# A three-part decoder layer on eight cores: attention outputs of 12 batches rearranged by DMA through device memory, and the first pass of the scores in 128x32 tiles

## The chip, the cores and the metric

One Trainium2 chip, all eight cores. Each core works on 16 of 128 batches with a copy of all weights, and no core waits for another. The metric is device time in microseconds (us) of the slowest core, lower is better.

## What is computed

A decoder layer on `x` of 128 x 128 x 256, in float32. B = 128 batches, S = 128 tokens, H = 256, 16 heads of 16.

```python
# self attention, key j >= query i
qkv = x @ w_qkv + b_qkv;  q, k, v = heads of qkv
scores = einsum('bhid,bhjd->bhij', q, k) * 0.25;  scores = where(j >= i, scores, -inf)
x = layernorm(x + (softmax(scores) @ v) @ w_out + b_out)
# cross attention: queries x, keys and values ctx, |i - j| <= 64
x = layernorm(x + (softmax(masked scores) @ ctx) @ W_proj.T + b_proj)
# 8 experts of width 64, the best 2 of each token
x = layernorm(x + sum over the 2 experts of w_e * (silu(x @ Wu_e) * (x @ Wv_e)) @ Wo_e)
```

## The kernel before

**Order of the work.** Each core has 16 batches k of 128 tokens. The program has no loop over stages. Five tables, `SYNC_PLAN`, `TENSOR_PLAN`, `SCALAR_PLAN`, `VECTOR_PLAN` and `GPSIMD_PLAN`, give every step of every batch a turn, a number, and `timetable` (line 244) sorts an engine's steps by it. Each engine then issues its steps in that order and waits on semaphores where it needs another engine. So steps of several batches lie mixed on each engine, and a step that waits holds up all behind it on its engine. The index i is 0 for self attention and 1 for cross attention, and u = 0 to 3 are units of four heads.

**Stacks.** Scores need more precision than one bf16 product gives. Each of q, k, x1 and ctx is split into three bf16 parts (by ACT, DVE and POOL), and DMAs (`stack_pair`, line 445; `stack_x1`) copy them into stacks of 96 rows, six terms a head, so that one bf16 matmul of 99 rows sums six products and the coarse mask. All go through SyncE's queue (SP), except those of k, which ACT issues.

**First pass.** `scores_of` (line 607) computes the scores of a unit with queries on the partitions: 4 matmuls of 128x128 into one of two banks `bank_s`. `fine_mask` (line 627) adds the mask at the edge with 4 matmuls in tiles of 128x32, one for each 32 partitions. DVE takes the row maxima (`maximum`, line 949). Once DVE has, PE may fill that bank again. POOL splits the maxima in two, PE transposes them (`max_transpose`), ACT copies them out and SP puts them into the stacks as two more rows (`stack_max1`, `stack_max2`).

**Second pass.** `scores_T` computes the scores with keys on the partitions, less the maxima; ACT exponentiates (line 871), POOL masks, and `weigh` (line 660) multiplies with the values in four 128x32 tiles. `bank_o` then holds, for head a of unit u, 16 output rows and one row of sums in partitions 32a to 32a+16, with tokens along the columns.

**From there to the projection**, the place of the change: ACT copies `bank_o` to `o_sb` (`sums_out`, line 874); PE transposes it back with 4 transposes (`tokens`, line 674), so that tokens are on partitions; DVE takes the reciprocal of 16 sums a token and multiplies (`normalise`, line 957); PE transposes twice (`att_transpose`, line 681); ACT copies to `attT` (`att_out`, line 880); and `project` (line 690) multiplies with `w_out` or `W_proj`. `o_sb` is one buffer, `att` and `attT` are one for each attention. Then follow residual and layer norm on DVE with a reciprocal root on POOL, and the experts.

**Opening.** Before the first scores, PE runs matmuls on zeros (`warm`, two of 128x512 at each turn), which compute nothing that is used.

## Time and profile before

| | us |
|---|---|
| median of 3 runs | 353.16 (351.38 to 354.40) |
| profiled execution, its own time | 354.41 |
| its span, core 0 (slowest) | 352.6 |
| spans of the other cores | 344.4 to 350.4 |
| TensorE (PE) busy, core 0 | 329.4 (93%) |
| VectorE (DVE) busy | 266.5 (76%) |
| GpSimd (POOL) busy | 240.7 (68%) |
| ScalarE (ACT) busy | 191.0 (54%) |
| moved by DMA | 39.89 MB, mean 113 GB/s |

The span runs from the first to the last instruction of a core. Busy is the union of an engine's instructions. Those of PE are pipelined and overlap, so the time that a matmul takes from its neighbours is read from the distance between starts in the timeline, and not from its duration. PEld is PE's loading of weights. An f32 matmul appears as two records, a bf16 matmul and a transpose as one. PEclk is the granted clock, 1.00 for 2.4 GHz and 0.50 for 1.2 GHz.

### The profile page before, as it was taken

What the parts mean: (1) busy time and instruction counts of PE and PEld (TensorE: products, weight loads), DVE (VectorE), ACT (ScalarE), POOL (GpSimd) and SP (SyncE); (2) the same over time, 40 slices, a digit from 0 to 9 for tenths busy, and PEclk for the clock granted to TensorE, in tenths of its full rate; (3) what the DMA queues carried; (4) which work ended last, traced back from release to release, by engine and by line L of the source; (5) the groups of instructions that cost most, each with busy time, mean ns of one, the idle gap of its engine ahead of it and who ended that gap; (6) DMA issues with size and microseconds to landing.
All of it is one profiled execution on the core that took longest, in us unless ns stands there. A gap on an engine that the chain in (4) does not pass through costs nothing.

```text
span 352.6 us, 10600 instructions; the slowest of 8 cores (344.4 to 352.6 us)
## 1 busy us (share of the span) xinstructions
PE 329.4 (93%) x3752; PEld 262.3 (74%) x3752; DVE 266.5 (76%) x621; ACT 191.0 (54%) x457; POOL 240.7 (68%) x456
## 2 busy tenths in 40 slices
PE   8758889799989999999999999999999999999993
PEld 3545767588767788788788888888887878778772
DVE  4965865588768877799786888877788777895674
ACT  2412562766835865655655756455565667446320
POOL 4431985788866997588786878778668776758321
PEclk9985969899999999999999999999999999999999
DMA  5897867564495307532547355042421231101001
GB/s 150 236 233 170 201 176 203 132 177 113 106 212 149 98 4 189 157 93 47 144 132 191 98 165 137 19 127 59 126 76 43 60 94 47 45 5 47 2 15 45
DMA packets 48541, 39.89 MB, mean 113 GB/s; under 512 B 6889, under 2 KB 45929, under 8 KB 48489
## 3 DMA queue, kind: packets, MB, share of 16 engines
q1 hardware_dynamic: 41577, 32.92, 36.3%
q10 hardware_dynamic: 6912, 6.29, 7.1%
q8 instruction: 30, 0.49, 0.6%
q14 instruction: 22, 0.18, 0.2%
HBM read 11.67 MB, written 2.10 MB: 39 GB/s over the span
## 4 chain that ended last, share of the span: by engine, by line
PE 67%; DMA 7%; issue 7%; POOL 6%; SPq 5%; DVE 4%; ACT 3%; ACTq 1%; POOLq 0%; DVEq 0%
PE bank_l L734 10%; PE bank_s L623 8%; PE bank_t L655 7%; PE bank_o L669 6%; PE bank_l L753 6%; PE bank_s L697 4%; PE bank_l L589 4%; PE bank_s L634 4%; PE bank_o L678 4%; PE bank_l L697 3%; DMA stack_q<-part_q 2%; DMA stack_k<-part_k 2%; PE bank_x L685 2%; PE bank_l L602 2%; SPq L449 2%
## 5 line engine op out<-in xcount | busy, mean ns | idle before, releaser
L953 DVE TENSOR_REDUCE negmax<-bank_s 128x4 f32<-128x512 f32 x128 | 85.5, 683 | 23.6 <-PE bank_s L634 21.0
L871 ACT ACTIVATE probs<-bank_t 128x512 f32<-128x512 f32 x128 | 74.8, 597 | 30.6 <-PE bank_o L669 14.8
L1139 POOL TENSOR_SCALAR_AFFINE_SELECT probs<-probs 128x512 f32<-128x512 f32 x64 | 41.9, 664 | 8.1 <-ACT probs L871 7.6
L669 PE MATMUL bank_o<-probs,val 128*32 128x128 f32 x1024 | 40.9, 277 | 0.9 <-POOL probs L1139 0.9
L1144 POOL TENSOR_SCALAR_AFFINE_SELECT probs<-probs 128x256 f32<-128x256 f32 x64 | 28.8, 450 | 17.3 <-ACT probs L871 17.2
L1160 POOL TENSOR_SCALAR vareps<-meanvar 128x1 f32<-128x1 f32 x48 | 12.1, 253 | 34.6 <-DVE meanvar L993 33.9
L623 PE MATMUL bank_s<-stack_k,stack_q 99*128 99x128 bf16 x256 | 26.3, 237 | 7.3 <-DMA stack_k<-part_k 6.5
L753 PE MATMUL bank_l<-wo_sb,hid 128*128 128x256 f32 x128 | 31.2, 386 | 0.7 <-ACT hid L919 0.7
L589 PE MATMUL bank_l<-xT_hl,wqkv_hl 128*128 128x256 f32 x192 | 30.8, 303 | 1.1 <-POOL xT_hl L1183 0.6
L1163 POOL TENSOR_TENSOR rstd<-vareps,mhalf 128x1 f32<-128x1 f32 x48 | 28.2, 587 | 4.0
L669 PEld LDWEIGHTS bank_o<-probs,val 128*32 128x32 f32 x1024 | 25.0, 110 | 5.2 <-issue 2.0
L1146 POOL TENSOR_SCALAR_AFFINE_SELECT probs<-probs 128x256 f32<-128x256 f32 x64 | 28.6, 447 | 0.0
L589 PEld LDWEIGHTS bank_l<-xT_hl,wqkv_hl 128*128 128x128 f32 x192 | 26.0, 201 | 3.5 <-issue 1.9
L623 PEld LDWEIGHTS bank_s<-stack_k,stack_q 99*128 99x128 bf16 x256 | 17.8, 106 | 12.5 <-issue 10.9
L734 PE MATMUL bank_l<-wu_hl,x2T_hl 128*128 128x512 f32 x96 | 26.3, 409 | 0.2 <-DVE z L985 0.2
L753 PEld LDWEIGHTS bank_l<-wo_sb,hid 128*128 128x128 f32 x128 | 23.1, 190 | 4.4 <-ACT hid L919 1.1
L734 PE MATMUL bank_l<-wv_hl,x2T_hl 128*128 128x512 f32 x96 | 26.2, 408 | 0.0
L634 PE MATMUL bank_s<-mask_sb,ident_b 128*32 128x128 bf16 x512 | 26.2, 230 | 0.0
L655 PE MATMUL bank_t<-stack_q,stack_k 101*128 101x128 bf16 x256 | 24.7, 228 | 0.0
L655 PE MATMUL bank_t<-stack_x,stack_ctx 101*128 101x128 bf16 x256 | 23.1, 220 | 1.0 <-DMA stack_x<-negmax_T 1.0
L623 PE MATMUL bank_s<-stack_ctx,stack_x 99*128 99x128 bf16 x256 | 23.3, 219 | 0.5 <-DMA stack_x<-part_x 0.5
L1008 DVE TENSOR_SCALAR x<-z,meanvar,rstd 128x256 f32<-128x256 f32 x32 | 18.6, 584 | 4.6 <-POOL rstd L1163 4.3
(102 smaller groups left out, 761.9 us busy)
## 6 DMA issues: line engine op xcount, KB each, us to landing
stack_q<-part_q SPq DMA_DIRECT2D x48, 128.0 KB, 3.4
stack_k<-part_k ACTq DMA_DIRECT2D x48, 128.0 KB, 3.5
stack_ctx<-part_ctx SPq DMA_DIRECT2D x48, 128.0 KB, 3.0
stack_x<-part_x SPq DMA_DIRECT2D x96, 64.0 KB, 2.1
ctxT_sb<-in_ctxT SPq DMA_DIRECT2D x8, 256.0 KB, 3.4
xT_sb<-in_xT SPq DMA_DIRECT2D x8, 256.0 KB, 3.2
xtok_sb<-in_x SPq DMA_DIRECT2D x8, 256.0 KB, 3.4
ctxtok_sb<-in_ctx_tok SPq DMA_DIRECT2D x8, 256.0 KB, 3.0
```

Of the source, the lines that this page charges most:

```text
L589: mm = pe.matmul(bank_l[b][:, t * 2 * P:(t + 1) * 2 * P], wqkv_hl[:, wp, c, (2 * b + t) * P:(2 * b + t + 1) * P], xT_hl[:, ring, xp, c, :] ...
L623: pe.matmul(bank[:, a * P:(a + 1) * P], stacked_rows(q, slice(0, KS), k, h), stacked_rows(kk, slice(0, KS), k, h), start=True, stop=False, ...
L634: mm = pe.matmul(bank[rows].rearrange("p (a n) -> p a n", a=HPU)[:, :, c:c + MB], ident_b[:, rows], mask_sb[:, i, None, :].broadcast_to([P ...
L655: mm = pe.matmul(bank_t[u % 2][:, a * P:(a + 1) * P], stacked_rows(kk, slice(0, KS + 2), k, h), stacked_rows(q, slice(0, KS + 2), k, h), s ...
L669: mm = pe.matmul(bank_o[VW * a:VW * a + VW, u * P:(u + 1) * P], val[:, k % 4, HPU * u + a, :], probs[:, u, a, :], start=True, stop=True, t ...
L734: mm = pe.matmul(bank_l[n][:], x2T_hl[:, k % 2, xp, c, :], (wu_hl, wv_hl)[n][:, wp, c, :], start=(m == 0), stop=(m == len(PRODUCTS) - 1))
L753: mm = pe.matmul(bank_l[0][:, 0:D], hid[:, k % 2, f, :], wo_sb[:, f, :], start=(f == 0), stop=(f == FT - 1))
L871: act.activation(probs[:, u].rearrange("p a n -> p (a n)"), bank_t[u % 2][:], ACT.Exp, scale=SCALE).then_inc(exped[i], 1)
L953: dve.tensor_reduce(negmax[i][:, HPU * u:HPU * (u + 1)], bank_s[u % 2][:].rearrange("p (a n) -> p a n", a=HPU), AX_X, ALU.max, negate=True ...
L1139: pool.affine_select(out=pr, in_=pr, compare_op=ALU.is_ge, fill=0.0, base=0, pattern=[[0, HPU], [-1, P]], channel_multiplier=1).then_inc(m ...
L1144: pool.affine_select(out=hi, in_=hi, compare_op=ALU.is_ge, fill=0.0, base=0, pattern=[[0, HPU], [-1, W]], channel_multiplier=1)
L1146: pool.affine_select(out=lo, in_=lo, compare_op=ALU.is_ge, fill=0.0, base=W, pattern=[[0, HPU], [1, W]], channel_multiplier=-1).then_inc(m ...
```

## The change

**Outputs by DMA.** In batches 2 to 13 (`BY_DMA`) of both attentions `tokens`, `att_transpose` and `att_out` go. After `sums_out`, SP writes `o_sb` to device memory (`spill`) and reads it back twice (`gather`): the 16 output rows of each head into `attT`, packed without gaps, and the row of sums into `att`, repeated 16 times, so that it lies in the same shape. DVE takes the reciprocal of all 128x256 sums and multiplies in `attT`. `project` reads that. The rows of `w_out`, `W_proj` and the bias of v are loaded in the order that this packing has; batches 0, 1, 14 and 15 (`BY_PE`) still go through PE, with the product written in that order.

**First pass in tiles.** `scores_of` computes each head by 4 matmuls in 128x32 tiles, one for each 32 queries, in place of one of 128x128. The number of score matmuls goes from 512 to 2048.

**Also:** SP issues the first part of the stacks of k instead of ACT; `w_out` and its biases are loaded ahead of the first stacks; there are 31 turns of `warm` and not 18; `bank_o` is free after `sums_out`, and no more after `normalise`, in the 12 batches; and all five tables are new.

```diff
+    BY_PE = (0, 1, NB - 2, NB - 1)
+    BY_DMA = tuple(k for k in range(NB) if k not in BY_PE)
...
+        spill_o = [nc.dram_tensor(f"spill_o{i}", (2, 2, P, KT * P), F32) for i in (1, 2)]
...
+            def spill(i, k):
+                n = before(BY_DMA, k)
+                sp.wait_ge(o_out[i], k + 1)
+                wait(sp, gathered[i], 32 * (n - 1))
+                sp.dma_start(spill_o[i].ap()[n % 2].rearrange("g p n -> p g n"),
+                             o_sb[:].rearrange("p (g u) n -> p g (u n)", g=2)).then_inc(spilled[i], 16)
+
+            def gather(i, k):
+                n = before(BY_DMA, k)
+                sp.wait_ge(spilled[i], 16 * (n + 1))
+                wait(sp, proj_psum[i], k)
+                rows = spill_o[i].ap()[n % 2].rearrange("g (a v) n -> (g a) v n", v=VW)
+                sp.dma_start(attT[i][:].rearrange("p t n -> p (t n)"), rows[:, 0:HD]).then_inc(gathered[i], 16)
+                sp.dma_start(att[i][:].rearrange("p h d -> p (h d)"),
+                             rows[:, HD:HD + 1].broadcast_to([2 * HPU, HD, KT * P])).then_inc(gathered[i], 16)
...
                 for a in range(HPU):
                     h = HPU * u + a
-                    pe.matmul(bank[:, a * P:(a + 1) * P], stacked_rows(q, slice(0, KS), k, h),
-                              stacked_rows(kk, slice(0, KS), k, h), start=True, stop=False, skip_group_check=True)
+                    for r in range(P // MB):
+                        rows = slice(MB * r, MB * (r + 1))
+                        pe.matmul(bank[rows, a * P:(a + 1) * P], stacked_rows(q, slice(0, KS), k, h)[:, rows],
+                                  stacked_rows(kk, slice(0, KS), k, h), start=True, stop=False,
+                                  tile_position=(0, MB * r), skip_group_check=True)
...
-                pe.wait_ge(attT_out[i], k + 1)
+                if k in BY_PE:
+                    pe.wait_ge(attT_out[i], before(BY_PE, k) + 1)
+                else:
+                    pe.wait_ge(normed[i], k + 1)
...
+                if k in BY_DMA:
+                    dve.wait_ge(gathered[i], 32 * (before(BY_DMA, k) + 1))
+                    num, den = attT[i][:].rearrange("p t n -> p (t n)"), att[i][:].rearrange("p h d -> p (h d)")
+                    dve.reciprocal(den, den).then_inc(recip_done[i], 1)
+                    dve.wait_ge(recip_done[i], k + 1)
+                    dve.tensor_tensor(num, num, den, ALU.mult).then_inc(normed[i], 1)
+                    return
...
-    ("stack_k", 0): (30, 69, 204, 326, 517, 784, 1129, 1411),
...
+    ("spill", 0): (None, None, 321, 401, 445, 555, 677, 825, 965, 1123, 1309, 1402, 1548, 1625, None, None),
+    ("gather", 0): (None, None, 355, 435, 527, 622, 707, 853, 995, 1161, 1339, 1465, 1595, 1674, None, None),
```

The first scores on PE before, batch 0, with full width and tile taking turns (`bank_s` written by L623 is a unit's scores, by L634 its mask; `maxed1` tells that DVE has read the bank):

```order
L623 MATMUL bank_s<-stack_k,stack_q 128x128 [waits maxed1]
L623 MATMUL bank_s<-stack_k,stack_q 128x128 x3
L634 MATMUL bank_s<-mask_sb,ident_b 32x4x32 x4
L623 MATMUL bank_s<-stack_k,stack_q 128x128 [waits maxed1]
L623 MATMUL bank_s<-stack_k,stack_q 128x128 x3
L634 MATMUL bank_s<-mask_sb,ident_b 32x4x32 x4
```

The same place after, where scores and mask both are in tiles of 32:

```order
L672 MATMUL bank_s<-stack_k,stack_q 32x128 [waits maxed1]
L672 MATMUL bank_s<-stack_k,stack_q 32x128 x15
L684 MATMUL bank_s<-mask_sb,ident_b 32x4x32 x4
L672 MATMUL bank_s<-stack_k,stack_q 32x128 [waits maxed1]
L672 MATMUL bank_s<-stack_k,stack_q 32x128 x15
L684 MATMUL bank_s<-mask_sb,ident_b 32x4x32 x4
```

There each unit has 16 score matmuls for 4, and no change of tile size between scores and mask.

DVE before, at the normalisation of batch 4 of self attention (L962, L965) with the maxima around it (L953):

```order
L962 RECIPROCAL rden<-bank_o 128x16 [waits normed1,tok_psum1]
L965 TENSOR_TENSOR att<-bank_o,rden 128x256 [waits attT_psum1,recip_done1]
L953 TENSOR_REDUCE negmax<-bank_s 128x4 [waits scores2] x2
L953 TENSOR_REDUCE negmax<-bank_s 128x4 [waits scores1]
L985 TENSOR_TENSOR z<-bank_l,x 128x32x8 [waits x1b_ready,proj_psum2]
L989 BN_STATS stats<-z 128x6 [waits summed2]
L993 BN_AGGR meanvar<-stats 128x2 [waits stats_out2]
```

And after, at the same normalisation (L1018, L1020):

```order
L1009 TENSOR_REDUCE negmax<-bank_s 128x4 [waits max_lo2,scores2]
L1009 TENSOR_REDUCE negmax<-bank_s 128x4 [waits scores2]
L1074 TENSOR_SCALAR x<-z,meanvar,rstd 128x256 [waits rstd_out2]
L1009 TENSOR_REDUCE negmax<-bank_s 128x4 [waits scores2]
L1018 RECIPROCAL att<-att 128x256 [waits gathered1]
L1020 TENSOR_TENSOR attT<-attT,att 128x256 [waits recip_done1]
L1009 TENSOR_REDUCE negmax<-bank_s 128x4 [waits scores2]
L1083 MAX top<-bank_x 128x8 [waits logit_psum]
```

The reciprocal has 16 times the elements, waits for the gathers in place of PE's transposes, and stands between the maxima of cross attention.

SP before, at the stacks of q of batches 6 and 7 (L449 and L506 are stacked terms, L512 maxima):

```order
L449 DMA stack_q<-part_q 16x8x512 [waits part2_q,scoresT1]
L449 DMA stack_q<-part_q 16x8x512
L506 DMA stack_x<-part_x 16x8x256 [waits part1_x1]
L506 DMA stack_x<-part_x 16x8x256 x2
L512 DMA stack_x<-negmax_T 2x16x128 [waits maxT_out2]
L506 DMA stack_x<-part_x 16x8x256 [waits part2_x1]
L506 DMA stack_x<-part_x 16x8x256
L506 DMA stack_x<-part_x 16x8x256 [waits part3_x1]
L449 DMA stack_q<-part_q 16x8x512 [waits part3_q,scoresT1]
```

And after, where the first spill and gather (L543, L552, L553) lie among them:

```order
L529 DMA stack_x<-part_x 16x8x256 x2
L543 DMA spill_o<-o_sb 128x2x256 [waits o_out1]
L529 DMA stack_x<-part_x 16x8x256 [waits part2_x1]
L529 DMA stack_x<-part_x 16x8x256
L535 DMA stack_q<-negmax_T 2x16x128 [waits maxT_out1,scoresT1]
L467 DMA stack_q<-part_q 16x8x512 [waits qk_head,scoresT1]
L467 DMA stack_q<-part_q 16x8x512 x2
L552 DMA attT<-spill_o 128x1x256 [waits proj_psum1,spilled1]
L553 DMA att<-spill_o 128x1x256
L529 DMA stack_x<-part_x 16x8x256 [waits part3_x1]
L467 DMA stack_k<-part_k 16x8x512 [waits qk_head,scoresT1]
```

The gather stands six transfers behind its spill, and a term of x1, the maxima and k's stack are queued around the two.

## Rows read from the trace of the kernel before

**Rows 1.** The page: the span, busy time of the engines, PE in 40 slices

```profile
span 352.6 us, 10600 instructions; the slowest of 8 cores (344.4 to 352.6 us)
PE 329.4 (93%) x3752; PEld 262.3 (74%) x3752; DVE 266.5 (76%) x621; ACT 191.0 (54%) x457; POOL 240.7 (68%) x456
PE   8758889799989999999999999999999999999993
```

**Rows 2.** Busy time by stretch, core 0; columns in the first line

```profile
core 0: us, PE busy (x) PEld busy (x) DVE busy (x) ACT busy (x) POOL busy (x), PEclk, DMA share, GB/s
65.00:325.00 260.00, 256.68 (x3209) 209.09 (x3210) 206.83 (x510) 158.83 (x385) 199.48 (x398) 0.99 0.39 102
22.00:27.00 5.00, 0.41 (x2) 0.00 (x0) 1.43 (x2) 0.84 (x2) 0.00 (x0) 0.97 1.13 237
27.00:34.00 7.00, 6.64 (x52) 4.18 (x52) 4.24 (x7) 1.35 (x3) 1.69 (x3) 0.50 0.90 195
```

**Rows 3.** Waits of PE, whole span: us in total, times, longest

```profile
PE bank_s L623 <- DMA stack_k<-part_k: 6.5, 2, 4.8
PE bank_x L685 <- DVE rest_x L1057: 2.0, 1, 2.0
PE bank_t L655 <- DMA stack_x<-negmax_T: 1.0, 1, 1.0
```

**Rows 4.** Span and mean granted clock of two cores

```profile
core 0: 352.6 us, clock 0.964
core 2: 344.4 us, clock 0.985
```

**Rows 5.** Timeline of PE, 185 to 190 us: start, us, line, names, tile, shape

```profile
185.91 0.39 PE L623 MATMUL bank_s<-stack_ctx,stack_x 99*128 99x128 bf16 x4
186.14 0.39 PE L655 MATMUL bank_t<-stack_q,stack_k 101*128 101x128 bf16 x4
...
186.68 0.30 PE L634 MATMUL bank_s<-mask_sb,ident_b 128*32 128x128 bf16 x8
186.91 0.98 PE L602 MATMUL bank_l<-wqkv_hl,xT_hl 128*128 128x256 f32 x6
187.72 0.38 PE L713 MATMUL bank_x<-ident_f,x 128*128 128x128 f32 x2
187.94 0.39 PE L655 MATMUL bank_t<-stack_q,stack_k 101*128 101x128 bf16 x4
188.16 0.39 PE L623 MATMUL bank_s<-stack_ctx,stack_x 99*128 99x128 bf16 x4
188.48 0.24 PE L634 MATMUL bank_s<-mask_sb,ident_b 128*32 128x128 bf16 x4
188.55 0.39 PE L669 MATMUL bank_o<-probs,val 128*32 128x128 f32 x8
188.87 0.61 PE L721 MATMUL bank_x<-gatew_sb,x2T 128*128 128x8 f32 x4
```

**Rows 6.** Groups of PE, the transposes of o_sb: busy us, mean ns, idle before

```profile
L678 PE MATMUL bank_o<-ident_f,o_sb 128*128 128x128 f32 x128 | 20.2, 281 | 0.4 <-ACT o_sb L878 0.3
```

**Rows 7.** Groups of DVE by shape, same columns

```profile
L953 DVE TENSOR_REDUCE negmax<-bank_s 128x4 f32<-128x512 f32 x128 | 85.5, 683 | 23.6 <-PE bank_s L634 21.0 <-POOL negmax_hl L1155 1.4
...
L965 DVE TENSOR_TENSOR att<-bank_o,rden 128x256 f32<-128x256 f32 x32 | 13.6, 424 | 1.1
...
L962 DVE RECIPROCAL rden<-bank_o 128x16 f32<-128x16 f32 x32 | 7.9, 248 | 6.1 <-PE bank_o L678 6.0
...
L1017 DVE MAX8 top<-bank_x 128x8 f32<-128x8 f32 x16 | 2.6, 164 | 5.0 <-PE bank_x L721 5.0
```

**Rows 8.** DMA issues: names, count, KB each, median us to landing

```profile
xT_sb<-in_xT SPq DMA_DIRECT2D x8, 256.0 KB, 3.2
...
out<-y_sb SPq DMA_DIRECT2D x16, 128.0 KB, 1.8
```

**Rows 9.** Timeline of SyncE's queue, one run of issues

```profile
144.19 3.79 SPq L449 DMA_DIRECT2D stack_q<-part_q  x6
```

399 lines of the change are left out of this document (215 added, 184 removed), and 10 rows, old and new, of tables (SCALAR_PLAN, SYNC_PLAN).

## Prediction

> **What bounds the kernel now.** I read the page first [rows 1]: TensorE (PE) is busy 93% of the span, VectorE (DVE) 76%, and the PE row of the 40 slices stands at 9 almost throughout from a quarter of the span on. Then the stretches [rows 2]: from 65 to 325 us PE is busy 256.7 of 260 us, DVE 206.8, ScalarE (ACT) 158.8, GpSimd (POOL) 199.5. The waits of PE [rows 3] hold nothing large there: two for stacked keys and one of 2.0 us lie in the opening, and after it none is over 1.0 us. So between 65 and 325 us PE's own work sets the pace, and DVE is the next engine, with 53 us idle. The opening is another matter. From 22 to 27 us PE is busy 0.4 of 5 us (it waits for a transfer of stacked keys [rows 3]), and from 27 to 34 us the granted clock is 0.50, the lower level of 1.2 GHz [rows 2]. That costs by core: core 2 with a mean clock of 0.985 takes 344.4 us, core 0 with 0.964 takes 352.6, and the slowest core is the time [rows 4].
>
> **Transposes removed.** In 12 batches and both attentions, 4 transposes of `o_sb` and 2 of `att` go, 24 x 6 = 144. Two transposes before another step take 187.94 - 187.72 = 0.22 us from start to start [rows 5], 0.11 each (the mean of 281 ns [rows 6] is a latency and overlaps). 144 x 0.11 = 15.8 us leave PE, all of it work that nothing else hides.
>
> **Scores in 128x32 tiles.** One unit was 4 matmuls and becomes 16. Before: 186.14 - 185.91 = 0.23 us a unit [rows 5]. After: if four column tiles run side by side, four matmuls last as long as one did. Two rows bound that. Eight fine-mask matmuls in bf16 tiles, 186.68 to 186.91, are 0.23 us with a change of tile size at the end (about 0.10, below), so 0.065 for four [rows 5]: 0.26 us a unit, +0.03 x 128 = 4 us. Eight f32 tile matmuls take 188.87 - 188.55 - 0.10 = 0.22 us, 0.11 for four: were that the rate at which tile matmuls can be supplied, a unit took 0.44 us, +27 us over 128 units. The low end is a group at the old step of 0.055, 0.22 a unit, 1 us less than now. The bf16 row is nearer and also starts from a change of size, so I take +1 us.
> A rule weighs against this part. The Trainium skill ("TensorE: Matmul & The Clock Gate", Part 1) has an issue floor of about 25 ns between matmul starts however small they are. By it a unit of 16 would be 0.40 us and the change would add 22 us. The trace disagrees for tiles: four fine masks run from 188.48 to 188.55, where the floor asks 0.10 [rows 5]. A longer series is not in this trace, so it stays a rival.
>
> **Changes of tile size.** Scores of full width followed by a fine mask in tiles need 188.48 - 188.16 = 0.32 us, not 0.23 [rows 5]: a change costs about 0.10. With scores and mask in one size that pair is free, but what stood before the scores now pays. By the order of instructions there are 220 changes before and 208 after: -1.2 us.
>
> So PE loses 15.8 + 1.2 - 1 = 16 us of work in the stretch, and needs about 244 of its 260.
>
> **The division on DVE.** Before: RECIPROCAL of 128x16 at 248 ns and a product at 424 [rows 7]. After, in the 24 cases, the sums arrive repeated over 16 rows, and RECIPROCAL runs over 128x256. The product stays (about 0.42). The trace has no reciprocal of 256, so bound it. TENSOR_REDUCE of 512 elements takes 683 ns and MAX8 of 8 takes 164 [rows 7]: 1.03 ns an element on about 156. A reciprocal of 16 at that rate would be 172, and it is 248. If the 76 ns more are fixed, 256 elements take 248 + 240 x 1.03 = 0.50 us (+6 us over 24). If the excess goes with the elements, one costs (248 - 156) / 16 = 5.75 ns and 256 take 1.63 us, +1.38 each, 33 us over 24. If all 248 ns went with the elements it would be 4.0 us, +89 us. I take 1.63, since the row of 16 elements less the constant of the other rows gives it.
> The Trainium skill ("VectorE: DVE Perf Modes", on the eight ALU slices) says that a reciprocal is an iterated division with a repeat count of 8. If that means eight clocks of its 0.96 GHz an element, 256 elements would take about 2.3 us, 49 us over 24. By that rule the time would come near 364, which is case B below. The row of 16 agrees with a price by the element, but speaks for less than eight clocks.
>
> So DVE goes from 206.8 to 240 us in the stretch and passes PE. This is the step that decides: PE gets its 16 us, and DVE has only 20 of its 53 idle us left if the stretch stays at 260. PE, the bound of today, is served at nearly every moment because DVE has slack. DVE sits in the middle of the chain, with two banks of scores ahead of it, and in each batch the maxima queue behind the two long reciprocals. I give it a use of 0.94: 240 / 0.94 = 255, so -5 us. (0.99, as PE's busy share is now, gives 243; 0.90 gives 267.)
>
> **Transfers and their queue.** Each of the 24 cases adds a spill of 256 KB and two gathers of 128 KB. A 256 KB load lands in 3.2 us and a 128 KB store in 1.8 [rows 8]; with three issues of 0.6 the way is 3.2 + 1.8 + 1.8 = 6.8 us, where three short PE and ACT steps stood. It is hidden while other batches fill PE and DVE. What it can cost: `o_sb` is one buffer, held about 4 us longer each time, and the next `sums_out` on ACT waits for it, with exponentials behind. Moved bytes rise by 12.6 MB in 260 us, 48 GB/s on 102, the DMA share from 0.39 to about 0.57 [rows 2]: room in the mean, bursts in places. SyncE's queue issues six transfers in 3.79 us [rows 9], 0.63 each. By the order it has 290 and gets 389 (24 spills, 48 gathers, 24 parts of k taken over from ACT, 3 for split constants), in the middle 24.5 a batch: 15.4 us of some 19. Behind a spill or gather that waits stand stacked terms and maxima, which PE needs. I put +2 us on this; the bounds are 0 and the 12 batches x 1 us that a missed landing could give. ACT loses 24 copies and 24 issues, off the path (101 us idle).
>
> **Opening.** 26 more warm matmuls, 24 of them ahead of the first scores. They fill 24 x 0.21 = 5 us of the idle 22 to 27 us, so they cost nothing, and the clock should not fall there. Core 0's clock loss is 0.036 x 353 = 12.7 us, core 2's 5.2 [rows 4]. Bounds: 0 (other idle spots make it fall anyway) and -8 us. `w_out` and its bias are loaded ahead of the first stacks: up to +1.5 us. I take -3.
>
> **Sum.** -5 + 2 - 3 = -6 us. The profiled execution took 354.4 us (span 352.6), 1.2 above the median of 353.16. 354.4 - 6 = 348.4, and on the median's footing 347.2. I predict 348.
>
> **Rivals.**
> *A: the reciprocal is cheap* (0.50 us). DVE stays at 213 us, PE remains the bound, 16 us x 0.95 come off, with the opening -3 and +1 for transfers: 353 - 17 = 336. For it: only 16 elements were ever timed, a fixed start is possible. Against: no other DVE row has such a constant.
> *B: slower, by the division on DVE.* One mechanism: each reciprocal holds the in-order DVE so long that the maxima behind it come late and PE stands still. DVE's limit is reached when 206.8 + 24 x (r - 0.25) exceeds 0.94 x 265, that is r above 2.0 us, counted with the gain of the opening. At r = 2.4 us, a third of the way from 1.63 to the upper bound: 258 / 0.94 = 275, +15 + 2 - 3: 367. At r = 1.63 and a use of 0.90: 267, +7 + 2 - 3: 359. I name the middle, 363.
> *C: the supply of tile matmuls* at the f32 rate: 244 + 27 = 271 us for PE, +11 + 2 - 3: about 363. For it: no row shows more than eight small bf16 tiles in a series. Against: those eight. The floor of 25 ns on that page of the Trainium skill would make it 358.
> *D: SyncE's queue* decides, one us lost in each of 12 batches beyond the forecast: 359.
>
> **Chances.** A change within 1% (349.6 to 356.7) can hardly be told from none here. Forecast, DVE takes over and the time falls a little: 0.46, own range 340 to 356. A 0.27, B 0.17, C 0.05, D 0.05. The forecast's 0.46 splits into 0.19 faster by over 1%, 0.20 within, 0.07 slower. With A all faster and B, C, D nearly all slower: faster 0.46, same 0.22, slower 0.32. The range goes from 333 (A with some more) to 362 (into B and D).
>
> **What would show it.** The mean of RECIPROCAL 128x256 decides: 1.6 us is the forecast, 0.5 is A, above 2.0 is B. With the forecast, DVE's busy share from 100 to 300 us rises from 0.8 to over 0.9, and PE shows idle time released by the maxima (`negmax`). Sixteen tile matmuls should start within 0.22 to 0.26 us before the next step; 0.40 or more is C. Opening: granted clock 1.0 from 22 to 34 us on most cores. D would be PE waiting for stacked terms or maxima rows with SyncE issuing without a pause. The prediction is wrong if PE is still busy over 97% of the middle, or if DVE is not and PE waits on transfers.

## The result and the profile after

| | before | after |
|---|---|---|
| median, us | 353.3 (351.4 to 354.4) | 382.0 (379.5 to 382.3) |
| ratio | 1 | 1.079, 95% [1.076, 1.083] |
| span of the profiled execution, us | 352.6, core 0 | 380.5, core 1 |
| PE busy / DVE busy, 100 to 300 us | 197.1 / 159.3 | 175.9 / 175.6 |

Now and then a run is slower, at a lower granted clock: the ratios leave such runs out, the medians are over all runs.

The change costs 28.7 us where a gain of about 5 was forecast, and the time lies 20 us above the range. First the page after, beside [rows 1]: the span, the busy times, PE, DVE and the granted clock in 40 slices, and the chain that ended last.

```profile
span 380.5 us, 13435 instructions; the slowest of 8 cores (368.6 to 380.5 us)
PE 329.2 (87%) x5170; PEld 255.2 (67%) x5170; DVE 301.0 (79%) x621; ACT 184.6 (49%) x433; POOL 238.1 (63%) x456
PE   8798798879988798979888998969888978999993
DVE  5598667338986798999979898967999667988664
PEclk9969999687999899999998999969999999999999
PE 30%; DVE 22%; SPq 18%; DMA 12%; issue 9%; POOL 5%; ACT 2%; POOLq 0%; ACTq 0%; DVEq 0%
```

The row of nines that PE had is gone. No engine has one now. The chain that ended last, which lay on PE for 67% of the span before, is on PE for 30%: it goes from PE to DVE, to SyncE's queue, to a landing and back. The stretches, beside [rows 2]:

```profile
core 1: us, PE busy (x) PEld busy (x) DVE busy (x) ACT busy (x) POOL busy (x), PEclk, DMA share, GB/s
22.00:27.00 5.00, 5.00 (x24) 4.27 (x23) 4.91 (x5) 1.72 (x4) 2.15 (x1) 0.65 0.76 157
27.00:34.00 7.00, 5.61 (x141) 3.94 (x140) 5.78 (x10) 1.98 (x4) 1.06 (x3) 1.00 0.71 197
65.00:345.00 280.00, 245.32 (x4259) 192.80 (x4256) 232.76 (x480) 144.09 (x341) 187.26 (x380) 0.95 0.51 140
```

PE is busy 245.3 of 280 us. That is near the forecast's 244, but it is not the same work: this stretch holds 1732 of the 2048 score matmuls (108 of 128 units), where 65 to 325 us held 448 of 512 before (112 units). Over the whole span PE is busy 329.2 us against 329.4, so the 16 us of work that were to go do not show here. DVE is busy 232.8 of 280, a share of 0.83; the forecast needed 0.94. Over the whole span it has 301.0 us against 266.5, 34.5 more, where 33 were forecast.

The mean clock of 0.95 is new too. The granted clock is 0.50 from 127.9 to 131.0, from 206.5 to 209.7 and from 312.3 to 315.5 us, and shortly before, PE had stood idle for 2.0, 1.6 and 2.0 us in one piece. So it comes with the idle time, and costs in turn. By core, beside [rows 4]:

```profile
core 0: 368.6 us, clock 0.986
core 1: 380.5 us, clock 0.946
```

Core 0 has about the clock that core 2 had before (0.985), and takes 368.6 us against 344.4. By that pair, 24.2 of the 28.7 us are there at an equal mean clock; that is an estimate, as the two cores work on different batches.

The waits of PE, beside [rows 3] (us in total, times, longest):

```profile
PE bank_l L750 <- DVE attT L1020: 9.3, 8, 2.3
PE bank_s L750 <- DVE negmax L1009: 5.1, 5, 1.7
PE bank_s L672 <- DMA stack_x<-part_x: 4.1, 2, 2.5
PE bank_t L705 <- DMA stack_q<-negmax_T: 3.6, 3, 3.0
```

Line 750 is the projection. It now waits for DVE's product (line 1020), which before stood behind two PE steps. The second row is another kind of wait. The projection of self attention writes into one of the `bank_s` (`take`, which waits for `maxed`), so DVE must first have taken the maximum of the scores that lie there, and this maximum stands behind the reciprocal and the product in DVE's order. One of the five cases, DVE and then PE:

```profile
161.96 1.10 DVE L1020 TENSOR_TENSOR attT<-attT,att 128x256 f32<-128x256 f32 x1
162.98 1.27 DVE L1009 TENSOR_REDUCE negmax<-bank_s 128x4 f32<-128x512 f32 x2
164.40 0.89 PE L750 MATMUL bank_s<-wout_sb,attT 128*128 128x256 f32 x3 [1.68 <-DVE negmax L1009]
```

The product ends at 163.06, the second maximum at 164.25, and the projection starts 0.15 us later. So PE waits on both: 9.3 us until the product has ended (and 0.9 more in one case with a `bank_s`), 5.1 until a maximum behind it has. The groups of DVE that answer to [rows 7]:

```profile
L1009 DVE TENSOR_REDUCE negmax<-bank_s 128x4 f32<-128x512 f32 x128 | 85.0, 681 | 21.9 <-PE bank_s L684 20.6 <-POOL negmax_hl L1221 0.9
L1018 DVE RECIPROCAL att<-att 128x256 f32<-128x256 f32 x24 | 41.9, 1744 | 8.2 <-DMA att<-spill_o 8.2
...
L1020 DVE TENSOR_TENSOR attT<-attT,att 128x256 f32<-128x256 f32 x24 | 13.7, 573 | 0.8
```

The reciprocal takes 1.74 us, forecast 1.63. So the deciding number of the prediction was nearly right and the time was wrong all the same. One case of the first kind shows how that goes. DVE from 146.7 us, then PE, then SyncE's queue:

```profile
146.73 1.25 DVE L1009 TENSOR_REDUCE negmax<-bank_s 128x4 f32<-128x512 f32 x2
149.53 1.75 DVE L1018 RECIPROCAL att<-att 128x256 f32<-128x256 f32 x1 [1.56 <-DMA att<-spill_o]
151.32 0.42 DVE L1020 TENSOR_TENSOR attT<-attT,att 128x256 f32<-128x256 f32 x1
```

```profile
149.89 0.40 PE L672 MATMUL bank_s<-stack_ctx,stack_x 99*32 99x128 bf16 x16
150.12 0.23 PE L684 MATMUL bank_s<-mask_sb,ident_b 128*32 128x128 bf16 x4
150.28 0.40 PE L705 MATMUL bank_t<-stack_x,stack_ctx 101*128 101x128 bf16 x4
151.80 0.48 PE L750 MATMUL bank_l<-wproj_sb,attT 128*128 128x256 f32 x1 [1.13 <-DVE attT L1020]
```

```profile
144.82 0.65 SPq L552 DMA_DIRECT2D attT<-spill_o  x1
145.51 0.59 SPq L553 DMA_DIRECT2D att<-spill_o  x1
```

The second gather is issued until 146.10 and DVE starts its reciprocal at 149.53: 3.4 us of landing, 1.56 of which DVE stands still. Then 1.75 + 0.42, and PE, out of other work at 150.7, stands 1.13 us. Both engines idle in turn on one chain, and that chain is what a busy share of 0.83 on one and 0.88 on the other looks like. The first two PE rows answer rival C: 16 tile matmuls last 150.12 - 149.89 = 0.23 us to the next step, as forecast, and not 0.40 or 0.44.

### The profile page after: what moved, and what is told of

It reads as the page before. It is cut to its first block, busy times and chain, and to the rows that moved or that the text cites. A ratio compares the mean times of both kernels' runs of the same rounds, so it can differ in the third digit from the quotient of the medians.

```text
span 380.5 us, 13435 instructions; the slowest of 8 cores (368.6 to 380.5 us)
## 1 busy us (share of the span) xinstructions
PE 329.2 (87%) x5170; PEld 255.2 (67%) x5170; DVE 301.0 (79%) x621; ACT 184.6 (49%) x433; POOL 238.1 (63%) x456
## 4 chain that ended last, share of the span: by engine, by line
PE 30%; DVE 22%; SPq 18%; DMA 12%; issue 9%; POOL 5%; ACT 2%; POOLq 0%; ACTq 0%; DVEq 0%
DVE att L1018 8%; DMA att<-spill_o 6%; SPq L467 6%; DVE negmax L1009 5%; SPq L529 5%; PE bank_l L787 4%; PE bank_t L705 4%; PE bank_s L672 4%; PE bank_o L719 3%; PE bank_l L806 3%; PE bank_s L750 2%; PE bank_l L750 2%; DMA stack_x<-part_x 2%; DMA xT_sb<-in_xT 2%; SPq L515 2%
## 5 line engine op out<-in xcount | busy, mean ns | idle before, releaser
L924 ACT ACTIVATE probs<-bank_t 128x512 f32<-128x512 f32 x128 | 74.6, 598 | 41.1 <-PE bank_t L705 26.3
L1205 POOL TENSOR_SCALAR_AFFINE_SELECT probs<-probs 128x512 f32<-128x512 f32 x64 | 43.5, 692 | 17.8 <-ACT probs L924 17.7
L719 PE MATMUL bank_o<-probs,val 128*32 128x128 f32 x1024 | 49.0, 291 | 1.4 <-POOL probs L1205 1.4
L1018 DVE RECIPROCAL att<-att 128x256 f32<-128x256 f32 x24 | 41.9, 1744 | 8.2 <-DMA att<-spill_o 8.2
L1226 POOL TENSOR_SCALAR vareps<-meanvar 128x1 f32<-128x1 f32 x48 | 11.5, 239 | 41.9 <-DVE meanvar L1059 41.6
L1210 POOL TENSOR_SCALAR_AFFINE_SELECT probs<-probs 128x256 f32<-128x256 f32 x64 | 28.1, 439 | 12.8 <-ACT probs L924 12.5
L684 PE MATMUL bank_s<-mask_sb,ident_b 128*32 128x128 bf16 x512 | 30.1, 228 | 1.1 <-issue 1.1
L672 PE MATMUL bank_s<-stack_ctx,stack_x 99*32 99x128 bf16 x1024 | 25.0, 225 | 5.9 <-DMA stack_x<-part_x 4.1
L750 PE MATMUL bank_l<-wproj_sb,attT 128*128 128x256 f32 x64 | 19.3, 428 | 11.8 <-DVE attT L1020 9.3
L1212 POOL TENSOR_SCALAR_AFFINE_SELECT probs<-probs 128x256 f32<-128x256 f32 x64 | 28.1, 440 | 0.0
L672 PE MATMUL bank_s<-stack_k,stack_q 99*32 99x128 bf16 x1024 | 26.5, 230 | 1.9 <-DVE negmax L1009 1.3
L636 PEld LDWEIGHTS bank_l<-xT_hl,wqkv_hl 128*128 128x128 f32 x192 | 26.9, 206 | 1.7 <-issue 0.7
L672 PEld LDWEIGHTS bank_s<-stack_ctx,stack_x 99*32 99x32 bf16 x1024 | 18.0, 99 | 11.2 <-DMA stack_x<-part_x 5.2
```

The source lines that it names most:

```text
L636: mm = pe.matmul(bank_l[b][:, t * 2 * P:(t + 1) * 2 * P], wqkv_hl[:, wp, c, (2 * b + t) * P:(2 * b + t + 1) * P], xT_hl[:, ring, xp, c, :] ...
L672: pe.matmul(bank[rows, a * P:(a + 1) * P], stacked_rows(q, slice(0, KS), k, h)[:, rows], stacked_rows(kk, slice(0, KS), k, h), start=True, ...
L684: mm = pe.matmul(bank[rows].rearrange("p (a n) -> p a n", a=HPU)[:, :, c:c + MB], ident_b[:, rows], mask_sb[:, i, None, :].broadcast_to([P ...
L719: mm = pe.matmul(bank_o[VW * a:VW * a + VW, u * P:(u + 1) * P], val[:, k % 4, HPU * u + a, :], probs[:, u, a, :], start=True, stop=True, t ...
L750: mm = pe.matmul(bank[:, 0:D], attT[i][:, t, :], w[:, t, :], start=(t == 0), stop=(t == KT - 1))
L924: act.activation(probs[:, u].rearrange("p a n -> p (a n)"), bank_t[u % 2][:], ACT.Exp, scale=SCALE).then_inc(exped[i], 1)
```

## The experiments

Times are medians, ratios to the kernel before in the same session. E1 to E3 and the changed kernel form a square: with and without the division, with and without the transfers.

**E1 to E3, the square.** E1 puts a product in the reciprocal's place; E2 takes the transfers out, and with them the wait of the copy into `o_sb` for the spill; E3 does both. The results leave out the division or the reordering in 12 batches.

```diff
-                    dve.reciprocal(den, den).then_inc(recip_done[i], 1)
+                    dve.tensor_scalar(den, den, 1.0, None, ALU.mult).then_inc(recip_done[i], 1)
```
```diff
-    ("spill", 0): (None, None, 321, 401, 445, 555, 677, 825, 965, 1123, 1309, 1402, 1548, 1625, None, None),
-    ("gather", 0): (None, None, 355, 435, 527, 622, 707, 853, 995, 1161, 1339, 1465, 1595, 1674, None, None),
...
-                        used["o_sb"] = spilled[i], 16 * (before(BY_DMA, k) + 1)
+                        used.pop("o_sb", None)
...
-                    dve.wait_ge(gathered[i], 32 * (before(BY_DMA, k) + 1))
+                    dve.wait_ge(o_out[i], k + 1)
+                    wait(dve, proj_psum[i], k)
```

> The changed kernel, with the 24 reciprocals of 128x256 replaced by a product with 1.0 of the same shape; the division by the sums is left out in 12 batches, all else stays. The changed kernel takes 382 us, the one before 353. Theory (the long reciprocal, 1.74 us each, holds the in-order VectorE, whose maxima PE waits for): most of the loss goes, 343 to 355 us, and the waits of PE for negmax and attT shrink from 5 and 9 us to near nothing. Rival 'transfers' (the latency of spill and gather, or SyncE's queue of 389 issues): 370 us or more, since all transfers stay. Rival 'order' (the new tables themselves place the work badly): 365 to 375, only the DVE work saved beside it.

> The changed kernel without its 24 spills and 48 gathers: the normalisation waits for the copy of bank_o instead and works on what attT and att hold from earlier batches, so the reordering of 12 batches is left out; the long reciprocals stay. Theory (long reciprocal): still 368 to 380 us. Rival 'transfers': 345 to 355 us. Both in equal parts: about 365.

> Both edits at once: no spills and gathers, and no division in 12 batches (reordering and division left out there). What stays of the change is 144 transposes fewer, first-pass scores in 128x32 tiles, the longer warm-up and the new tables. Theory: 332 to 342 us, the 16 us of PE work now come through. Rival 'order' or 'tiles' (the tables or the tile matmuls cost time by themselves): 350 us or more. If the two effects add, the differences of the two single edits to the changed kernel sum to this one's; if they hide behind one another, this one gains more than the sum.

| us (ratio, 95%) | transfers | no transfers |
|---|---|---|
| long reciprocal | 382.0 (1.079 [1.076, 1.083]) | E2 364.2 (1.031 [1.026, 1.037]) |
| cheap product | E1 367.4 (1.040 [1.034, 1.046]) | E3 345.6 (0.977 [0.971, 0.983]) |

The division costs 14.6 us with transfers and 18.6 without, the transfers 17.8 and 21.8. Neither theory alone stands: E1 was expected at 343 to 355 by the first and above 370 by the second, and lies between, where the rival 'order' had it (365 to 375). E3 rules that rival out: without both, the changed kernel is 7.7 us faster than the one before, so tables and tiles are not the loss. The two costs add up, nearly. E3 is still 3.6 us above the range it was given (332 to 342). Busy times of the same 200 us in E1, E2 and E3:

```profile
100.00:300.00 200.00, 180.29 (x3238) 143.01 (x3237) 158.56 (x374) 110.80 (x263) 147.30 (x293) 0.98 0.56 153
```
```profile
100.00:300.00 200.00, 182.66 (x3246) 144.24 (x3244) 185.37 (x384) 114.33 (x271) 149.95 (x304) 0.99 0.39 104
```
```profile
100.00:300.00 200.00, 194.52 (x3492) 154.73 (x3481) 177.89 (x421) 120.17 (x286) 161.79 (x321) 1.00 0.40 108
```

Row 1 (E1) is the one to look at: DVE is busy only 158.6 of 200 us, no more than before the change, and PE idles 20 us all the same. So a busier DVE is not needed for a loss: waiting is enough. PE's largest waits there are 9.0 us for stacks of x1 and 4.4 for the product. In E2, with the long reciprocal and no transfers, the projection waits 5.0 us for a maximum and 4.2 for the product; in E3, with neither, no wait for the product or a maximum is left there that reaches 1 us.

**E4 and E6, the tiles.** E4 is the kernel before with 128x32 first-pass scores and nothing else; E6 the changed kernel without them.

```diff
-                    pe.matmul(bank[:, a * P:(a + 1) * P], stacked_rows(q, slice(0, KS), k, h),
-                              stacked_rows(kk, slice(0, KS), k, h), start=True, stop=False, skip_group_check=True)
+                    for r in range(P // MB):
+                        rows = slice(MB * r, MB * (r + 1))
+                        pe.matmul(bank[rows, a * P:(a + 1) * P], stacked_rows(q, slice(0, KS), k, h)[:, rows],
+                                  stacked_rows(kk, slice(0, KS), k, h), start=True, stop=False,
+                                  tile_position=(0, MB * r), skip_group_check=True)
```

> The kernel before with nothing but the first-pass scores in 128x32 tiles (its own tables and warm-up). Forecast of the prediction: no more than 1 us of PE either way, 352 to 355 us, perhaps 1 us less by fewer changes of tile size. Rival C (tile matmuls are supplied at the f32 rate, 0.44 us for 16): up to 27 us more, 375 to 380. A floor of 25 ns a matmul: about 373.

> The changed kernel with its first pass of scores undone to 128x128 (4 matmuls a unit), its tables and all else kept. The tiles alone cost 12 us on the kernel before. If the tile matmuls themselves cost that wherever they stand: 370 us. Theory: a unit of 16 takes 0.234 us to the next step, as one of 4 did, and what cost 12 us there was that its order has some 60 more changes of tile size; the tables of the changed kernel put tile work side by side, so full width brings the changes back there: 382 to 388 us, no faster than the changed kernel.

E4 took 365.4 us (1.029 [1.021, 1.037]), 10 to 12 more than the kernel before, where 2 at most were expected. E6 took 379.6 (1.075 [1.070, 1.079]), below the 382 to 388 expected, so in the changed kernel the tiles cost nothing or up to 2 us. In E4's timeline of PE:

```profile
170.22 0.41 PE L625 MATMUL bank_s<-stack_ctx,stack_x 99*32 99x128 bf16 x16
170.56 0.40 PE L658 MATMUL bank_t<-stack_x,stack_ctx 101*128 101x128 bf16 x4
170.88 0.24 PE L637 MATMUL bank_s<-mask_sb,ident_b 128*32 128x128 bf16 x4
170.95 0.40 PE L625 MATMUL bank_s<-stack_ctx,stack_x 99*32 99x128 bf16 x16
171.28 0.91 PE L700 MATMUL bank_l<-wproj_sb,attT 128*128 128x256 f32 x3
```

Sixteen tiles followed by full width take 170.56 - 170.22 = 0.34 us. Of these 0.23 are the tiles (150.12 - 149.89 above) and 0.11 the change of size. In the old order many scores stand between full-width steps, so they now pay a change on each side: counted over the whole trace there are 288 changes for 220, at 0.10 us each 7 us more of PE's work. The other 3 to 5 are idle time or a lower clock, which no run settled. In the changed tables it is the other way round: there are 208 changes with tiles and 340 in E6 without them. By 0.10 us each E6 has 13 us more of PE's work, and it is no slower. So what E6 shows is that PE's work does not set the time of the changed kernel; what tiles are worth in its order it can't show. An edit like this can't be priced apart from the order it stands in, nor where its engine is not the limit.

**E5 and E13, reciprocals nobody waits for.** The kernel before with 24 more reciprocals, whole at the head of the normalisation (E5) or in four parts, one there and three at later steps of the batch (E13). The edit shown is E5's.

```diff
+                if 2 <= k < NB - 2:
+                    dve.reciprocal(scratch[i][:], ones[:])
                 dve.wait_ge(recip_done[i], k + 1)
```

> The kernel before, with 24 more reciprocals of 128x256 on VectorE, at the head of the normalisation in batches 2 to 13 and on data nobody waits for; everything else stays. They add 24 x 1.74 = 42 us of work to an engine that is busy 207 of 260 us. Theory (so far, from the four runs: the division costs 15 to 18 us in the changed kernel, because the in-order engine stands in the middle of every batch's chain): 366 to 374 us, with the waits of PE for negmax up. If VectorE could use its idle time as the prediction took it (use 0.94): 248 / 0.94 = 264 against 260, so 355 to 359. If only the sum of the two engines' slack mattered and nothing were lost: 353.

> The kernel of e5 (373.5 us, +21 on the kernel before) with each of its 24 reciprocals of 128x256 cut into four of 128x64, behind the normalisation, the residual, the statistics and the layer norm of the same batch. The engine's added work stays at 24 x 1.7 us or a little more (4 x 0.43). Theory 'hold' (one instruction of 1.7 us makes the maxima late): 358 to 365. Theory 'sum of work' (what counts is that VectorE has 42 us more in a chain that has little slack, however it is cut): 371 to 377.

E5: 373.5 us (1.060 [1.056, 1.064]). E13: 361.5 us (1.026 [1.021, 1.030]). E13's 128x64 takes 526 ns, so it adds 50.5 us of DVE work against 40.7, and is 12 us faster. DVE and PE in E5 and in E13:

```profile
100.00:300.00 200.00, 184.49 (x2272) 148.56 (x2270) 174.46 (x386) 112.18 (x273) 140.14 (x281) 1.00 0.38 98
```
```profile
100.00:300.00 200.00, 192.81 (x2373) 156.10 (x2373) 178.21 (x461) 118.56 (x289) 147.96 (x296) 1.00 0.39 103
```

This is the cleanest answer to the failed step. E13 has DVE busier than the changed kernel (178 against 176 of 200 us), and PE is busy 193 where it is 176 there. The sum of DVE's work does not set the time; where the work stands does. I read E13 as "one instruction of 1.7 us makes the maxima late". E13 moved three quarters behind the product too, though, so it fits "the product is late" just as well. The trace of E5 tells which it was there. PE's largest wait, and one case of it, DVE and then PE:

```profile
PE bank_o L671 <- issue: 7.4, 8, 1.3
```
```profile
151.58 0.36 DVE L970 TENSOR_TENSOR att<-bank_o,rden 128x256 f32<-128x256 f32 x1
152.05 0.43 PE L671 MATMUL bank_o<-probs,val 128*32 128x128 f32 x8 [1.08 <-issue]
```

Line 671 is `weigh`, which fills `bank_o` for the next batch, and in the kernel before `bank_o` is free only after the product (line 970). The profile names no releaser, but PE starts 0.11 us after the product ends, and the same holds in all six of these waits that last 0.9 us or more. In E13 this row is down to 0.8 us, once. In E5 waits that a maximum ended come to 4.4 us, in E13 to 3.5. So what E13 wins back is in the main a product that no longer holds `bank_o`, and hardly an earlier maximum. The changed kernel has no such hold in its 12 batches (`bank_o` is free after the copy), so the price of E5 can't be carried over to it.

**E15, quarters in the changed kernel.** The same result, the reciprocal in four parts with another step of DVE let in after each.

```diff
-                    dve.reciprocal(den, den).then_inc(recip_done[i], 1)
+                    for n in range(4):
+                        part = den[:, 64 * n:64 * (n + 1)]
+                        pieces.append(lambda part=part: dve.reciprocal(part, part).then_inc(recip_done[i], 1))
...
```

> The changed kernel with each reciprocal of 128x256 cut into four of 128x64, and one other step of VectorE (a maximum, a residual, a step of the gate) let in after each, as far as there is room until the projection is due; then the product. It is the same result. VectorE's work rises by some 10 us (526 ns a piece, from e13). Theory 'hold' (12 of the 21 us of e5 went when the reciprocal was cut): 370 to 376. Rival (in the changed kernel the product, which the projection waits for, comes later by as much as the maxima come earlier): 380 to 385.

It took 398.1 us (1.122 [1.116, 1.127]): 16 us slower, where 6 to 12 faster were expected, and above the rival's 380 to 385 too. The waits of PE:

```profile
PE bank_l L750 <- DVE attT L1024: 21.8, 11, 3.4
PE bank_s L750 <- DVE attT L1024: 11.9, 8, 2.3
PE bank_s L672 <- DMA stack_x<-part_x: 5.4, 2, 4.7
```

The quarters take 49.2 us of DVE where the whole reciprocals took 41.9. The maxima were let in earlier and the product came later. The 5.1 us that the projection waited for a maximum are gone, and its wait for the product went from 10.2 (9.3 + 0.9) to 33.7 us. So "one long instruction holds the maxima" is the smaller part in this kernel, and the way to `attT` is what counts: copy, spill, gather, reciprocal, product, against the turn of the projection.

E16 has E15's quarters, the old warm-up, first-pass scores of full width and spills issued by ScalarE. Expected were 361 to 370 us if the gains added, 370 to 376 if they hid behind one another. It took 399.3 us (1.125 [1.121, 1.130]), no better than E15: beside the late product the three other edits give nothing.

**E9, E14 and E8, what of the transfers costs.** E9 keeps every transfer but sends the gathers to spare buffers, each behind the one before, and the normalisation waits for the copy alone; E14 is E9 with an eighth of the columns in each transfer; E8 is the changed kernel with spills issued by ScalarE. E9 and E14 leave the reordering out of the result. The cuts show a line of E9 and the added lines of E8.

```diff
-                sp.dma_start(attT[i][:].rearrange("p t n -> p (t n)"), rows[:, 0:HD]).then_inc(gathered[i], 16)
...
+                sp.dma_start(spare_T[i][:].rearrange("p t n -> p (t n)"), rows[:, 0:HD]).then_inc(gathered[i], 16)
```
```diff
+                    if k in BY_DMA:
+                        act.wait_ge(o_out[i], k + 1)
+                        wait(act, gathered[i], 32 * (n - 1))
+                        act.dma_start(spill_o[i].ap()[n % 2].rearrange("g p n -> p g n"),
+                                      o_sb[:].rearrange("p (g u) n -> p g (u n)", g=2)).then_inc(spilled[i], 16)
```

> The changed kernel with all its spills and gathers, but the gathers go to spare buffers and the normalisation waits for the copy of bank_o instead, so the reordering is left out of the result of 12 batches and no engine waits for a gather. It has the queue, the bytes and the longer hold of o_sb of the changed kernel (382 us) and the dependences of e2 (364 us). Theory 'latency' (the wait of the in-order VectorE and of the projection for the gathered data is what transfers cost): 364 to 369. Theory 'queue and bytes' (SyncE's issues, the held o_sb, the DMA share of 0.51): 378 to 382.

> The kernel of e9 (372 us: all spills and gathers, none waited for by the normalisation; reordering left out) with each transfer cut to an eighth of its columns. The number of issues, SyncE's waits and the order stay, 12.6 MB of traffic become 1.6. Without transfers it is 364 us (e2). Theory 'issues' (72 more issues of 0.6 us on SyncE and what waits in its queue): 370 to 373. Theory 'bytes' (the DMA engines are shared with the stacks): 364 to 367.

> The changed kernel with its 24 spills issued by ScalarE right behind the copy that they store, instead of by SyncE; the gathers stay on SyncE. The transfers cost 18 to 21 us in the changed kernel. Theory 'queue' (SyncE has 389 issues of 0.6 us, and one behind another delays the stacks and the spills): 374 to 379, since the spill starts at once and SyncE loses 24 x 0.6 us and its waits for the copies. Theory 'latency' (VectorE stands before the gathered sums): the spill starts earlier by the 1 to 2 us that it now waits in the queue, 376 to 380. No effect: 382; and if ScalarE's 24 issues delay its exponentials: up to 385.

E9: 372.3 us (1.053 [1.047, 1.059]). E14: 366.4 (1.040 [1.035, 1.045]). E8: 379.6 (1.078 [1.072, 1.083]). E9 lies between the ranges of its two theories. From E2 (364.2) up to the changed kernel the 17.8 us of the transfers split into 2.2 for issues and queue (E14 - E2, whose intervals overlap), 5.9 for bytes (E9 - E14), the longer hold of `o_sb` with them, and 9.7 for being waited for. By the ratios the parts are 3.1, 4.7 and 9.3. SyncE's queue, rival D, is little: E8 takes 24 of its issues away for 2.4 us at most, and its interval overlaps that of the changed kernel.

**E18 and E19, a shorter way.** E18 gathers the sums first and lets the reciprocal wait for them alone; E19 adds E8 and E6.

```diff
-                sp.dma_start(attT[i][:].rearrange("p t n -> p (t n)"), rows[:, 0:HD]).then_inc(gathered[i], 16)
                 sp.dma_start(att[i][:].rearrange("p h d -> p (h d)"),
-                             rows[:, HD:HD + 1].broadcast_to([2 * HPU, HD, KT * P])).then_inc(gathered[i], 16)
+                             rows[:, HD:HD + 1].broadcast_to([2 * HPU, HD, KT * P])).then_inc(sums_in[i], 16)
+                sp.dma_start(attT[i][:].rearrange("p t n -> p (t n)"), rows[:, 0:HD]).then_inc(gathered[i], 16)
...
-                    dve.wait_ge(gathered[i], 32 * (before(BY_DMA, k) + 1))
+                    dve.wait_ge(sums_in[i], 16 * (before(BY_DMA, k) + 1))
                     dve.reciprocal(den, den).then_inc(recip_done[i], 1)
                     dve.wait_ge(recip_done[i], k + 1)
+                    dve.wait_ge(gathered[i], 16 * (before(BY_DMA, k) + 1))
```

> The changed kernel with its two gathers of a case in the other order and on semaphores of their own: the repeated sums first, the reciprocal waits for them alone, the product for both. No work is added or taken from any engine; the second gather's 0.6 us of issue and its landing now lie beside the reciprocal. Theory 'way' (the projection is late by the length of spill, gather, reciprocal and product, in 24 cases): 0.6 to 1.2 us off the way each, of which not all is on the path: 374 to 379, PE's wait for attT well below 9.3 us. Theory 'work' (VectorE's 56 us of division are what counts): 381 to 383.

> The kernel of e18 with the spills issued by ScalarE (e8, -2.5 us alone) and first-pass scores of full width (e6, -2.5 us alone). If the three add: 370 to 374. If they hide behind one another: as the best of them, 375 to 379. It is above the kernel before (353) in any case.

E18: 378.7 us (1.069 [1.064, 1.073]), 3.3 below the changed kernel with no work taken from any engine. Its intervals and those of the changed kernel do not meet, but by little. E19: 376.7 (1.064 [1.060, 1.069]), so the small gains mostly hide behind one another. PE's wait for `attT` in E18, then in E19:

```profile
PE bank_l L752 <- DVE attT L1023: 7.1, 6, 2.2
```
```profile
PE bank_l L747 <- DVE attT L1025: 4.6, 7, 1.0
```

**E11, the division on GpSimd.**

```diff
+                pool.tensor_tensor(den, den, mone[:].broadcast_to([P, D]), ALU.pow).then_inc(powed, 1)
```

> The changed kernel with the division of its 12 batches on GpSimd: the sums to the power of -1 and the product there, in the place of GpSimd's order that the step had in VectorE's. VectorE loses 24 x 2.3 us. The division costs 15 to 18 us on VectorE (e1, e2 against e3). Theory (VectorE's order is what it held up): GpSimd is busy 238 of 380 us and takes it over while masks wait little behind it: 360 to 370 us. Rival: the power costs GpSimd over 4 us each and holds the masks of the probabilities instead, 375 to 390.

It took 1358.7 us, 3.85 times the kernel before:

```profile
L1249 POOL TENSOR_TENSOR att<-att,mone 128x256 f32<-128x256 f32 x24 | 987.5, 41145 | 8.0 <-DMA att<-spill_o 7.8
...
L1230 POOL TENSOR_TENSOR rstd<-vareps,mhalf 128x1 f32<-128x1 f32 x48 | 27.4, 572 | 4.1 <-POOL vareps L1227 0.2
```

That is far outside both ranges. A power over 256 elements takes 41 us on GpSimd. The kernel's own power, of one element, takes 0.57 us, and from that I had taken over 4 us at worst.

**E10, E7 and E17, the opening.** The changed kernel's warm-up in the kernel before (E10), the old one in the changed kernel (E7), and 12 more turns of warm matmuls in the kernel before, at another place (E17, whose edit is shown).

```diff
-    ("warm",): (10.10, 10.17, 10.23, 10.30, 10.37, 10.43, 10.50, 10.57, 10.63, 10.70, 10.77, 10.83, 27.10, 27.50, 42.10, 42.50, 55.10, 60.10),
+    ("warm",): (10.10, 10.17, 10.23, 10.30, 10.37, 10.43, 10.50, 10.57, 10.63, 10.70, 10.77, 10.83, 27.10, 27.50, 42.10, 42.50, 55.10, 55.15, 55.20, 55.25, 55.30, 55.35, 55.40, 55.45, 55.50, 55.55, 55.60, 55.65, 55.70, 60.10),
```

> The kernel before, with nothing changed but its row of warm matmuls: the 31 turns of the changed kernel in place of its 18 (each turn as it stands there, the 12 at 32 among them). The step 'opening' of the prediction: the clock does not fall from 22 to 34 us on most cores and the mean clock rises from 0.964 to 0.985 on the slowest: 347 to 352 us, taken 350. Rival: the extra matmuls stand before work that is already due and the clock falls in the other idle spots all the same: 353 to 356.

> The changed kernel with the 18 warm turns of the kernel before in place of its 31. The prediction gave the longer warm-up -3 us; by it this run is at 385. On the kernel before the same edit cost 5 us (e10: the matmuls stand ahead of projections that are due, and PE then idles all the same before the first scores); by that this run is at 376 to 379.

> The kernel before with 12 more warm matmuls directly ahead of its first scores, where PE has nothing due until the stacked keys land. If the clock's fall in that gap is worth what the prediction said and the place was wrong in e10: 349 to 352, faster than both kernels. If warm matmuls there only take the place of idle time and the clock falls in the next gap: 352 to 355. If PE has not reached that turn when the keys land: 355 to 358.

E10: 358.2 us (1.014 [1.012, 1.017]), slower by 1.4% and above both ranges. E7: 383.4 (1.081 [1.074, 1.088]), no difference from the changed kernel. E17: 351.5 (0.996 [0.993, 0.998]), faster than both kernels, by 0.4%. E10's timeline of PE:

```profile
14.99 5.13 PE L567 MATMUL bank_o<-idle_b 128*128 128x512 bf16 x23
19.77 1.06 PE L602 MATMUL bank_l<-wqkv_hl,xT_hl 128*128 128x256 f32 x6
...
25.33 1.24 PE L567 MATMUL bank_o<-idle_b 128*128 128x512 bf16 x5
31.62 0.58 PE L623 MATMUL bank_s<-stack_k,stack_q 99*128 99x128 bf16 x4 [5.05 <-DMA stack_k<-part_k]
```

and E17's:

```profile
22.21 5.79 PE L567 MATMUL bank_o<-idle_b 128*128 128x512 bf16 x26
27.83 0.39 PE L623 MATMUL bank_s<-stack_k,stack_q 99*128 99x128 bf16 x4
```

In E10 the added matmuls run from 15 to 20 us, ahead of projections that were ready, and ScalarE's queue issues its second run of key parts at 20.94 us where the kernel before does at 16.81. The keys land late, and the 5 us of idle are still there, behind. In E17 they run where PE has nothing else, from 22.2 us until the keys are there, and the first scores run at 0.39 us for four. Eight cores have a mean clock of 0.980 to 0.988 in E17; in [rows 4] it was 0.964 on the slowest. So a warm-up in the gap does bring something, 1.8 us where 3 were taken, and the place was wrong: the changed kernel's row (turn 32) is not in the gap of the kernel before. In the changed kernel itself it neither helps nor harms in time. The clock from 22 to 34 us is 0.99 or 1.00 on four of its eight cores and 0.85 to 0.88 on the others, where the prediction asked 1.0 on most. Why nothing of it reaches the time is not shown.

## Why the prediction was wrong

**What held.** The tile matmuls at 0.23 us a unit (0.22 to 0.26), the reciprocal at 1.74 us (1.63), and the work added to DVE (33 us forecast, 34.5 read). The product takes 573 ns where 0.42 was kept, 3.7 us in all. PE's 16 us less can be seen only where nothing waits: in E3 PE is busy 316.4 us over the span against 329.4, with some 5 us more of warm-up in it. In the changed kernel it is 329.2, and the 245.3 us beside the forecast's 244 are luck, as that stretch holds less of the work, part of it at the lower clock.

**The step that failed: a use of 0.94 for DVE.** It was to turn 240 us of work into 255 us of time. No row stood behind the 0.94. In the changed kernel the share is 0.83 over 280 us, and 0.88 from 100 to 300 us, where over 0.9 was to be seen. The prediction took the two engines as a bound and a slack, with a factor for the coupling. E1 shows PE idle 20 of 200 us at a DVE no busier than before, and E13 a DVE that is busier than the changed kernel's with PE at 0.96. A share of busy time is an outcome here and not a limit. What ran in its place is the wait: PE stands until the product has ended (10.2 us) or a maximum behind it has (5.1), and DVE stands until the gathers have landed (8.2). What the trace before did show, and the prediction did not use: between the copy and the projection stood transposes of 0.11 us, a product of 0.42 and a copy, and afterwards stand three transfers and 2.3 us of DVE in one piece. The division's price by the runs is 14.6 to 18.6 us, where the forecast had it, net of PE's gain, at -5.

**The second: +2 us for the transfers.** They cost 17.8 us beside the long reciprocal and 21.8 beside the cheap product. "It is hidden while other batches fill PE and DVE" is the sentence that was wrong. The way of 6.8 us was worked out, and its bound set at 1 us in each of 12 batches; but there are 24 cases, DVE stands still in its order before the landing (8.2 us in 7 waits, 17.7 in E1), and the bytes themselves cost 4.7 to 5.9 us. The upper bound of 12 was too low by a third.

**The third: -3 us for the opening.** The same row alone costs the kernel before 5 us (E10), and in the changed kernel it is worth nothing that can be told (E7).

**The changes of tile size.** -1.2 us was counted from the new order, and the traces have the same counts. That the tiles cost 10 to 12 us in the old order (E4) the prediction did not ask, since it priced the edit in its own tables.

**The rivals.** B named the right side and a part of the mechanism, the maxima behind the reciprocal (5.1 us of PE's waits). It set its point at 2.0 us a reciprocal, by the sum of DVE's work; at 1.74 the division already cost 14.6 to 18.6. Its variant "1.63 and a use of 0.90" gave 359. A is out by the 1744 ns, C by the timeline, D by E8 and E14. On C the Trainium skill ("TensorE: Matmul & The Clock Gate", Part 1) has a floor of 25 ns between starts; E4 and the changed kernel start 16 tile matmuls within 0.23 us, 14 ns each, so the measurement decides against it for column tiles. On the division the Trainium skill ("VectorE: DVE Perf Modes", on the eight ALU slices) led to an estimate of 2.3 us; the rows show 244 ns for 16, 526 for 64 and 1744 for 256 elements, some 6.2 ns an element, below that.

**The sum, as the runs have it.** -7.7 (all but transfers and division, E3), +21.8 (transfers, E1 - E3), +14.6 (division, changed kernel - E1): 28.7 us. That E3 gains 7.7 and not the 16 of PE's work is not settled; PE is busy 194.5 of 200 us there against 197.1, and E3 still has the longer warm-up.

## What to carry to other kernels

Price a step that sits between two in-order engines by its way, from the end of its producer to the start of its consumer, against the turn that the consumer has, and not by the busy time it adds: 24 ways longer by a spill, a gather and 1.5 us of division cost 36 us (382.0 - 345.6, E3), though no engine was full; 5 to 6 of them are the bytes. Ask too which buffers its end sets free: in E5 it was `bank_o`, in the changed kernel `attT` and, by the maxima behind it, a `bank_s`. A busy engine fed by short steps is no proof of slack in the others. And a filler belongs directly ahead of the instruction that waits (E17), not somewhere before it (E10); whether it lies in the gap is read from the timeline of the kernel at hand.

## What the runs showed of the hardware

- RECIPROCAL on VectorE goes by the element: 243 to 249 ns for 128x16, 526 to 531 for 128x64, 1696 to 1746 for 128x256.
- Sixteen bf16 matmuls in 128x32 tiles take 0.23 us to the next step, and 0.34 when the next step is of full width (E4).
- A power on GpSimd takes 41.1 us for 128x256 and 0.57 for 128x1.
- Small transfers with the same count of issues ran 4.7 to 5.9 us faster in all than 12.6 MB of them (E14, E9). From 100 to 300 us the DMA share was 0.42 in E14 and 0.53 in the changed kernel.
- With more idle time on PE its clock falls in the middle too: 0.95 from 65 to 345 us on the slowest core, where it was 0.99 from 65 to 325 us before. PE had been idle for 2.0, 1.6 and 2.0 us right before three of the falls.
